# Last stage of a four-layer kernel: residual through TensorE, row sums on ScalarE, identity products ahead of the widening

### What is the reference?

```python
def fp4_quant_dequant(x):            # blocks of 16 along the last dimension
    xb = x.reshape(shape[:-1] + (shape[-1] // 16, 16))
    scale = jnp.maximum(jnp.max(jnp.abs(xb), axis=-1, keepdims=True) / 6.0, 1e-12)
    idx = jnp.searchsorted(_MID, jnp.abs(xb / scale))
    return (_GRID[idx] * jnp.sign(xb) * scale).reshape(shape)

def fp4_linear(x, w):
    return jnp.einsum('bsk,nk->bsn', fp4_quant_dequant(x), fp4_quant_dequant(w))

def _L1_ffn_ref(x, w_gate, w_up, w_down):      # w_gate, w_up [352, 128], w_down [128, 352]
    h = jax.nn.silu(fp4_linear(x, w_gate)) * fp4_linear(x, w_up)
    return fp4_linear(h, w_down)

x = _layernorm(x + _L1_ffn_ref(x, ...), axis=-1)   # mean and variance of each row, eps 1e-5
```

### What was edited?

The changes are all in the last stage. TensorE starts each narrowing with two float32 products of the identity and the stored x, so that the residual is added in PSUM. ScalarE copies the sum to SBUF with a row sum, and takes the sum of squared deviations with a second pass; GpSimd makes the negated mean and the deviation of them. VectorE's addition, `bn_stats` and `bn_aggr` are gone. The transposes of x leave the widening and are done two turns ahead, scales of x four and rounding of x three turns ahead, and the order inside a turn is changed on every engine. TensorE issues four bf16 products of the identity (128x512) in each turn before the widening and twenty before the first transpose; nothing reads them.

```diff
+def keep_busy(pe, m, bank, n):
+    for _ in range(n):
+        pe.matmul(bank, m.ident_b[:], across(m.ident_b[:], 4), start=True, stop=True)
...
             def _(pe):
-                def widen(n):
+                def turn_x(n):
                     pe.wait_ge(x_ok, n + 1)
                     for j in range(2):
                         k = pe.transpose(b_xT[:, j * P:(j + 1) * P], x[:, j, :], m.ident[:])
                     k.then_inc(xT_ps, 1)
+
+                def widen(n):
+                    keep_busy(pe, m, b_hT[:, 0, :], 4)
                     pe.wait_ge(xT_ok, n + 1)
                     wait(pe, h_ok, n)
...
                 def narrow(n):
+                    wait(pe, y_ok, n)
+                    for j in range(2):
+                        row = times(pe, n, 2) + j
+                        pe.matmul(b_y[:, j * D:(j + 1) * D], m.ident[:], m.x_all[:, bass.ds(row, 1), :], start=(j == 0), stop=False,
+                                  skip_group_check=True)
                     pe.wait_ge(hT_ok, n + 1)
-                    wait(pe, y_ok, n)
...
                 def step(n, q):
                     if there(n, 1):
                         widen(n + 1)
                     if there(n, -1):
+                        turn_h(n - 1)
+                    if there(n, 2):
+                        turn_x(n + 2)
+                    if there(n, -1):
                         narrow(n - 1)
 
+                keep_busy(pe, m, b_hT[:, 0, :], 20)
+                turn_x(0)
                 widen(0)
+                turn_x(1)
                 over_pairs(pe, step)
+                turn_h(N - 1)
                 narrow(N - 1)
...
             def _(act):
+                def take_y(n, q):
+                    act.wait_ge(y_ps, n + 1)
+                    for w in range(2):
+                        k = act.activation(s[:, q, w, :], b_y[:, w * D:(w + 1) * D], ACT.Identity, accum_out=row_sum[:, q, w:w + 1])
+                    k.then_inc(y_ok, 1)
+
+                def square_deviations(n, q):
+                    act.wait_ge(mean_ok, n + 1)
+                    for w in range(2):
+                        k = act.activation(off[:, w, :], s[:, q, w, :], ACT.Square, bias=less_mean[:, q, w:w + 1],
+                                           accum_out=square_sum[:, q, w:w + 1])
+                    k.then_inc(square_ok, 1)
...
                 def step(n, q):
+                    if there(n, -2):
+                        take_y(n - 2, q)
+                    if there(n, -3):
+                        layernorm_out(n - 3, 1 - q)
+                    if there(n, -2):
+                        square_deviations(n - 2, q)
+                    if there(n, 3):
+                        magnify_x(n + 3)
                     if there(n, 1):
                         activate(n + 1, 1 - q)
                     magnify_h(n)
                     if there(n, -1):
                         keep_h(n - 1)
-                    if there(n, 3):
-                        magnify_x(n + 3)
-                    if there(n, -3):
-                        layernorm_out(n - 3, 1 - q)
+                    if there(n, 2):
+                        keep_xT(n + 2)
...
             def _(g):
+                def negate_mean(n, q):
+                    g.wait_ge(y_ok, n + 1)
+                    g.tensor_tensor(less_mean[:, q, :], row_sum[:, q, :], by_d[:], ALU.mult).then_inc(mean_ok, 1)
...
                 def step(n, q):
-                    divide_h(n, q)
+                    if there(n, -1):
+                        scale_h(n - 1, 1 - q)
+                    if there(n, -2):
+                        negate_mean(n - 2, q)
                     if there(n, 2):
                         scale_x(n + 2, q)
                     if there(n, 3):
                         divide_x(n + 3, 1 - q)
-                    scale_h(n, q)
+                    divide_h(n, q)
                     if there(n, -2):
-                        deviation(n - 2)
+                        deviation(n - 2, q)
...
             def _(v):
-                def finish(n, q):
-
-                    v.wait_ge(y_ps, n + 1)
-                    wait(v, o_ok, n - 1)
-                    v.tensor_tensor(s[:, q], m.x_all[:, bass.ds(n * 2, 2), :], b_y[:, 0:2 * D].rearrange("p (j d) -> p j d", d=D),
-                                    ALU.add).then_inc(y_ok, 1)
...
                 def step(n, q):
                     multiply(n, q)
-                    if there(n, 2):
-                        round_x(n + 2)
+                    if there(n, 4):
+                        scales_x(n + 4, q)
                     if there(n, 3):
-                        scales_x(n + 3, 1 - q)
-                    if there(n, -2):
-                        finish(n - 2, q)
+                        round_x(n + 3)
                     round_h(n)
```

More of the change, by code:

```diff
@@ L1748, in fp4_feed_forward @@
         hT = sb("hT", [P, 2, 3 * P])
-        s, stats, mv = sb("s", [P, 2, 2, D]), sb("stats", [P, 2, 6]), sb("mv", [P, 2, 2])
+        s, off = sb("s", [P, 2, 2, D]), sb("off", [P, 2, D])
+        row_sum, square_sum, less_mean = sb("row_sum", [P, 2, 2]), sb("square_sum", [P, 2, 2]), sb("less_mean", [P, 2, 2])
+        by_d = sb("by_d", [P, 2])
         rs, bias = sb("rs", [P, 2]), sb("bias", [P, 2])
@@ L1755, in fp4_feed_forward @@
                              "grid_ok", "hq_ok", "hT_ps", "hT_ok", "y_ps", "y_ok"))
-        (chain_x, chain_h, stats_ok, gate_v, var_ok, chain_g, bias_ok, o_ok, xbig_ok, hbig_ok) = (
-            sem(w) for w in ("chain_x", "chain_h", "stats_ok", "gate_v", "var_ok", "chain_g", "bias_ok", "o_ok", "xbig_ok", "hbig_ok"))
+        (chain_x, chain_r, chain_h, mean_ok, square_ok, gate_g, chain_g, bias_ok, o_ok, xbig_ok, hbig_ok) = (
+            sem(w) for w in ("chain_x", "chain_r", "chain_h", "mean_ok", "square_ok", "gate_g", "chain_g", "bias_ok", "o_ok", "xbig_ok",
+                             "hbig_ok"))
         STEPS = SCALE_STEPS + GRID_STEPS
@@ L1767, in over_pairs @@
                 step(n, n % 2)
-            with eng.Fori(0, (N - 8) // 2) as i:
+            with eng.Fori(0, (N - 10) // 2) as i:
                 n = eng.snap(i * 2 + 5)
@@ L1771, in over_pairs @@
                 step(eng.snap(n + 1), 0)
-            for n in range(N - 3, N):
+            for n in range(N - 5, N):
                 step(n, n % 2)
@@ L1804, in widen, with turn_h @@
                     mm.then_inc(gu_ps, 1)
-                def narrow(n):
+                def turn_h(n):
                     pe.wait_ge(hq_ok, n + 1)
@@ L1812, in narrow @@
                     k.then_inc(hT_ps, 1)
+                def narrow(n):
+                    wait(pe, y_ok, n)
[3 more added lines that the diff above has]
+                                  skip_group_check=True)
                     pe.wait_ge(hT_ok, n + 1)
-                    wait(pe, y_ok, n)
                     for j in range(2):
@@ L1817, in narrow @@
                             mm = pe.matmul(b_y[:, j * D:(j + 1) * D], hT[0:hi - lo, j, c * P:(c + 1) * P], m.ff_down[0:hi - lo, c, :],
-                                           start=(c == 0), stop=(c == 2))
+                                           start=False, stop=(c == 2), skip_group_check=True)
                     mm.then_inc(y_ps, 1)
@@ L1832, in _, with keep_xT, activate @@
             def _(act):
-                def activate(n, q):
+                def keep_xT(n):
                     act.wait_ge(xT_ps, n + 1)
                     act.activation(xT[:], b_xT[:, 0:2 * P], ACT.Copy).then_inc(xT_ok, 1)
+                def activate(n, q):
                     act.wait_ge(gu_ps, n + 1)
@@ L1867, in step @@
                         keep_h(n - 1)
-                    if there(n, 3):
-                        magnify_x(n + 3)
-                    if there(n, -3):
-                        layernorm_out(n - 3, 1 - q)
+                    if there(n, 2):
+                        keep_xT(n + 2)
                 magnify_x(0)
                 magnify_x(1)
+                keep_xT(0)
                 activate(0, 0)
                 magnify_x(2)
+                keep_xT(1)
                 over_pairs(act, step)
+                take_y(N - 2, 0)
+                layernorm_out(N - 3, 1)
+                square_deviations(N - 2, 0)
                 keep_h(N - 1)
-                for n in range(N - 3, N):
-                    layernorm_out(n, n % 2)
+                take_y(N - 1, 1)
+                layernorm_out(N - 2, 0)
+                square_deviations(N - 1, 1)
+                layernorm_out(N - 1, 1)
             @block.gpsimd
@@ L1903, in scale_h, with deviation @@
                     by_scale(g, hq[:].rearrange("p j f -> p (j f)"), grid[:], hs[:, q, 0, :]).then_inc(hq_ok, 1)
-                def deviation(n):
-                    c = times(g, n, 3)
-                    g.wait_ge(var_ok, n + 1)
+                def negate_mean(n, q):
+                    g.wait_ge(y_ok, n + 1)
```

(57 more changed lines are left out.)

### Where does the old version spend its time?

How to read it: one execution, slowest core, us unless ns; L and a number is a source line. 1 busy time by engine, 2 the same in 40 slices (tenths; PEclk the granted TensorE clock), 3 DMA queues, 4 the chain that set the end, 5 groups by cost and what they waited for, 6 DMA issues and landing times. The chain is left out here.

```text
span 2514.2 us, 57678 instructions
## 1 busy us (share of the span) xinstructions
PE 2240.3 (89%) x16717; PEld 1536.6 (61%) x16717; DVE 1934.7 (77%) x4478; ACT 1576.9 (63%) x4330; POOL 1187.2 (47%) x2155
## 2 busy tenths in 40 slices
PE   5999999999999999989899479999999999957666
PEld 3777777777777777766556345555555555535444
DVE  6778777787777777865555478888888888669997
ACT  6666666676666666654323258888887887724443
POOL 4444444444444444437511345565565555245665
PEclk9999999999999999999999789999999999978987
DMA  9100000000000000001122100000000000000000
GB/s 275 34 1 0 0 0 0 0 0 0 0 0 0 0 0 0 0 1 38 55 73 71 34 7 7 5 6 6 4 6 6 6 4 5 2 2 15 15 15 21
DMA packets 55754, 44.87 MB, mean 18 GB/s; under 512 B 6592, under 2 KB 48768, under 8 KB 55680
## 3 DMA queue, kind: packets, MB, share of 16 engines
q1 hardware_dynamic: 48176, 29.58, 4.1%
q0 software_dynamic: 6016, 13.64, 1.8%
q10 hardware_dynamic: 1488, 0.74, 0.1%
HBM read 24.02 MB, written 19.92 MB: 17 GB/s over the span
## 5 line engine op out<-in xcount | busy, mean ns | idle before, releaser
L493 POOL TENSOR_TENSOR a_probs<-a_probs,a_rden 128x256 f32<-128x256 f32 (+1 forms) x512 | 412.3, 826 | 610.1 <-DVE a_rden L580 610.1
L426 ACT ACTIVATE a_probs<-a_masked,a_nmax 128x128 f32<-128x128 f32 (+1 forms) x1024 | 451.7, 447 | 3.9 <-DVE a_nmax L574 0.9
L1677 DVE TENSOR_REDUCE q_nmax<-ps 128x2 f32<-128x512 f32 x512 | 346.2, 688 | 65.5 <-PE ps L1286 63.3
L569 DVE TENSOR_TENSOR a_masked<-ps,a_mask 128x768 f32<-128x768 f32 x256 | 245.2, 958 | 144.2 <-PE ps L287 142.5
L412 ACT ACTIVATE a_qkT<-ps 128x512 f32<-128x512 f32 x256 | 151.8, 593 | 312.7 <-PE ps L277 312.7
L1440 ACT ACTIVATE gate_up<-ps 128x512 f32<-128x512 f32 x512 | 297.2, 605 | 52.1 <-PE ps L1311 44.1
L574 DVE TENSOR_REDUCE a_nmax<-a_masked 128x2 f32<-128x256 f32 (+1 forms) x512 | 259.2, 548 | 8.9
L287 PE MATMUL ps<-a_qkT 64*128 64x128 f32 (+1 forms) x2048 | 237.1, 350 | 2.6 <-ACT a_qkT L412 0.5
L1286 PE MATMUL ps<-pool_a 128*128 128x256 bf16 x1024 | 199.7, 278 | 43.3 <-DVE q_nmax L1677 33.9
L297 PE MATMUL ps<-ident,a_probs 128*128 128x128 f32 x1536 | 209.7, 273 | 1.0 <-POOL a_probs L493 0.9
L297 PEld LDWEIGHTS ps<-ident,a_probs 128*128 128x128 f32 x1536 | 183.7, 141 | 27.4 <-POOL a_probs L493 2.0
(11 more groups left out here) (281 smaller groups left out, 4759.6 us busy)
## 6 DMA issues: line engine op xcount, KB each, us to landing
sorted_x<-pool_a SPq DMA_DIRECT2D x5, 1024.0 KB, 10.5
e_x<-sorted_x SPq DMA_DIRECT2D x80, 64.0 KB, 1.8
sorted_y<-e_y POOLq DMA_DIRECT2D x40, 128.0 KB, 2.2
x_all<-in_x SPq DMA_DIRECT2D x8, 512.0 KB, 7.4
gate_up<-in_gate_up SPq DMA_DIRECT2D x1, 4096.0 KB, 15.2
out<-f_o SPq DMA_DIRECT2D x32, 128.0 KB, 1.8
sorted_x<-b_rows,slot POOLq DMA_INDIRECT x64
sorted_x<-pool_a SPq DMA_DIRECT2D x16, 64.0 KB, 1.5
```

Of the source, the lines that this page charges most:

```text
L426: e = act.activation(probs[:, c % 2, g, part], masked[:, c % 2, g, part], ACT.Exp, bias=nmax[:, c % 2, w, g:g + 1], accum_out=den[:, c % 2 ...
L493: g.tensor_tensor(part, part, spread(rden[:, c % 2, w, :], (w + 1) * P), ALU.mult).then_inc(p_ok, 1)
L569: v.tensor_tensor(masked[:, c % 2], b_s[:, :, 0:COLS], across(row, 2), ALU.add).then_inc(masked_ok, 1)
L1677: v.tensor_reduce(nmax[:, :, h], b_rows[h % 2].rearrange("p (w t) -> p w t", w=WIN), AX.X, ALU.max, negate=True).then_inc(max_ok, 1)
```

### What were the times without the change?

| | before |
|---|---|
| median of 3 runs (lowest to highest) | 2515.84 us (2515.22 to 2519.47) |
| profiled execution | 2516.09 us |
| span of its profile | 2514.2 us |
| granted TensorE clock, mean of the execution | 0.963 |
| products gate x up of the last stage | 32, the first starts at 2223.9 us, the last at 2493.8 us |
| busy from 2240 to 2515 us (275 us) | VectorE 241.31, TensorE 180.93, GpSimd 162.70, ScalarE 113.13 us |
| granted TensorE clock, slices of 20 us from 2240 to 2500 us | 0.74 to 1.00 |

### What happened to the run time?

Change in run time: -1.3%.

The changed kernel takes 2485.03 us, the median of 4 runs (2484.85 to 2487.49), beside 2517.65 us for the kernel before, also the median of 4 (2515.22 to 2520.62); the ratio is 0.9872, with a 95% interval from 0.9855 to 0.9889. It is faster by 1.3%, 32.6 us by the medians.

A forecast was written before the change was run, and what follows sets the result against it. The prediction took VectorE to bound the last stage, with two other loops close. At 7.9 us a turn, 24 us are saved over 30 turns and 2 us lost at the end: 2516 - 24 + 2 = 2494 us, between 2478 and 2512.

The forecast's parts named there:

- the first half of this cause: Last stage: VectorE bounds it, busy 241 of the last 275 us; 1.3 us of work a turn leaves its list.
- the length of the turn: Last stage: 7.9 us a turn instead of 8.71 us; 0.8 us less over 30 turns is 24 us.
- VectorE alone would make the turn 7.2 us: VectorE's list, last stage: without 1.3 us of work and some 0.2 us of waits, a turn would be 7.2 us.
- TensorE's loop would be about 7.5 us at the full clock: TensorE, last stage: 8.5 us at the present clock, about 7.5 us if identity products hold the full rate.
- ScalarE's loop would be some 7.8 us, and the turn therefore 7.9 us: ScalarE, last stage: new passes about 2.2 us, busy about 6 us, loop some 7.8 us with narrowing and waits.
- The twenty first products hide in the wait for the first x: TensorE, start of the last stage: the twenty identity products hide in the wait for the first x.
- The last turn costs 2 us or so more: End of the last stage: statistics pass through three engines instead of VectorE alone, costing 2 us or so.
- Slower, if the clock doesn't rise: TensorE's loop: identity products cost 1.5 us, ScalarE's list is longer, turn 8.9 us, 2524 us; chance of slower 0.07.

### Why was the prediction right in the whole, and which steps were off?

The forecast was 2494 us in a range from 2478 to 2512 us; measured were 2485.03 us against 2517.65 us, a ratio of 0.9872 (0.9855 to 0.9889). The main cause of the gain is that VectorE bounds the last stage and 1.3 us of work a turn left its list: a turn fell from 8.70 to 7.60 us, and 31 turns times 1.10 us are 34 us. With the residual and the statistics put back on VectorE, all else of the change kept, the kernel took 2528.30 us, 43 us more; its turn went back from 7.60 to 8.91 us. The shorter list brings most of its worth only together with the new order, as is told below. The forecast named the first half of this cause rightly. The step that failed is the length of the turn, sized at 7.9 us and measured at 7.60 us: 31 turns times 0.3 us are the 9 us by which the forecast was too slow. It expected ScalarE's loop to end last after the change, and it is still VectorE. That the sum came so near is in part luck: VectorE's own turn was put 0.4 us too short, ScalarE's loop too long.

- **VectorE alone would make the turn 7.2 us.** Too low: it waited for other engines only 1.1 of 200 us in the changed kernel, and the turn was 7.6 us. The sum of its instructions' mean lengths fell from 8.69 us a turn to 7.63 us, 1.06 us for 1.32 us of work removed. Some instructions are held while a GpSimd instruction runs, and this part grew: by the excess over their undisturbed length it was 1.2 us a turn before (the second rounding of x took 1159 ns instead of 425 ns, a scale of x 592 instead of 175 ns) and is 1.4 us after (that scale takes 1139 ns). The forecast left these waits as they were. The Trainium skill, page "SBUF — State Buffer", section "Who interferes with whom", says that a VectorE instruction in a two-port mode (`tensor_scalar` can enter one) or with two SBUF inputs contends with GpSimd, and that, of a two-port instruction and GpSimd's, the one that issued first blocks the other for its whole length. The trace agrees: the `tensor_scalar` on 16 elements lasted from 2405.64 to 2406.78 us, beside a GpSimd product that had started before it, at 2405.36 us, and ended at 2406.75 us.
- **TensorE's loop would be about 7.5 us at the full clock.** Its terms on TensorE held. With four identity products a turn the granted clock was 1.00 in mid-stage, and widening took 2.60 us, narrowing 1.60 us and the four products 1.03 us, where 2.5, 1.4 and 1 us were estimated. The loop as a whole was not measured, but it doesn't set the turn: in 220 us no widening waited for anything, and ScalarE waited for widenings 3.3 us in all.
- **ScalarE's loop would be some 7.8 us, and the turn therefore 7.9 us.** This is where the 0.3 us come from. ScalarE's busy time per turn went from 3.6 to 5.2 us (83.19 and 136.45 of 200 us, times the turn), not to about 6: the four new passes take some 1.5 us and not 2.2 (0.63 us from 2402.31 and 0.88 us from 2403.82 us in one turn). The wait for the narrowing, which is part of this loop, is 1.4 us a turn (41.3 us in 29 turns). A further 0.8 us a turn (14.9 and 7.1 us in 29 turns) went by in waits for GpSimd, which itself waited 52.8 us in these turns for VectorE's rounding of h. Without these the loop would be some 6.8 us, an estimate: 7.6 us less 0.8 us. VectorE waited for ScalarE only once in 200 us.
- **The twenty first products hide in the wait for the first x.** They don't: they hold the first transpose up by 2.0 us. It costs nothing, since the first widening is then 1.7 us shorter; without them the kernel took 2483.79 us, the same.
- **The last turn costs 2 us or so more.** From the last product to the end it was 20.4 us and is 21.7 us, 1.3 us.
- **Slower, if the clock doesn't rise.** It did rise, from 0.87 to 1.00 in mid-stage, and no run of the changed kernel has the products at the lower clock. Without any identity product the kernel took 2493.87 us, 8.8 us more. Nearly every third widening then takes 4.3 instead of 2.6 us at the lower clock, and such a turn is 8.5 instead of 7.6 us. The products cost little in the turn, since without them TensorE waits 0.6 us a turn for VectorE's product ahead of the widening. The Trainium skill, page "TensorE: Matmul & The Clock Gate", section "HAM oscillation — how this bites in real kernels", says that TensorE's idle gaps between groups of matmuls let the gate fall back to half rate, so that the next group starts slow. The trace agrees in part: over 200 us in mid-stage the granted clock was 0.94 without the products and 1.00 with them. But gaps of 1.33 us ahead of the narrowing and 0.67 us ahead of the widening stood before a slow widening, and gaps of 1.49 and 0.75 us, one turn earlier, before one at the full clock.

The three parts of the change don't add up singly, which the forecast didn't see. With the order of the kernel before inside a turn, the moved residual and statistics alone brought 0.43% (2508.53 us), with the identity products 0.67% (2502.40 us). In the latter the turn is 8.2 to 8.35 us. Its chain of waits runs in part along VectorE's list and in part along a round of GpSimd, ScalarE and TensorE, with the write-out, the squares and the take of y in front of the copy of x that the widening waits for. VectorE waits 0.33 us a turn for that round, and its list sums to 7.84 us instead of 7.63 us: one rounding of x is held longer (1549 instead of 425 ns), the scale of x less (403 instead of 1139 ns). The identity products alone, in the kernel before, brought nothing (2519.75 us, ratio 1.0006), and the new order with the identity products but the old statistics was slower than before (ratio 1.0044; its last stage took 305.8 us against 301.6 us, and VectorE's list summed to 9.05 us a turn against 8.69 us). Only with the order that takes these passes away from the widening does VectorE's shorter list bring most of its worth: 0.94% without and 1.28% with the identity products.

What stays open: which piece of the new order counts most, as it was never taken apart; what the new order does without the moved statistics and without the identity products, which was not run; and why the earlier stages, in which no kernel differs, take up to 5 us more in one profiled execution than in another.

### What carries over to other kernels?

Work that leaves a saturated engine is worth about its length only if no round across the other engines comes up behind it: when passes move to ScalarE, put them where no matmul waits for the copy behind them, and look the round up in the chain of waits. Matmuls whose result nobody reads are worth trying where TensorE's work at the lower clock lies on the path: here the same products gave nothing in the kernel before, 6 us with the moved statistics in the old order, and 9 us in the new one.

### What did the runs show of the hardware?

- A VectorE `tensor_scalar` of 16 float32 a partition took 0.17 us at the start of the stage in the changed kernel, with no GpSimd instruction beside it, and 1139 ns in the mean in mid-stage, where it runs beside a GpSimd product; `tensor_reduce` (886 ns) and `reciprocal` (253 and 428 ns) kept their lengths in all kernels. A GpSimd product of 620 ns took 1370 ns where VectorE instructions with two SBUF inputs ran beside it (old order with identity products, from 2355.08 us).
- An activation with a row sum leaves a second instruction of 187 to 198 ns, whose span overlaps the first: the pair of 274 + 198 ns comes every 0.27 us, from 2402.31 to 2402.58 us in the changed kernel.
- At the start of the stage in the changed kernel the clock rose under the twenty identity products: it was granted at 0.50 from 2214 to 2217 us, at 0.69 in the next and at 1.00 from 2218 us on, the lower and the higher of its two levels, 1.2 and 2.4 GHz. Their weight loads come every 0.43 us at first, and then eleven of them in 2.26 us.
